# Gate logits of batches 1 to 3 with the gate as stationary weights, then transposed; hit sums in the rounded format

## What was changed

The gate is widened to 128 columns, of which 112 are zeros, on GpSimd at the start of the program. For batches 1 to 3 it becomes the weights and 256 tokens of z the moving operand: four matmuls instead of eight, with logits on partitions. ScalarE copies them from PSUM to SBUF, TensorE transposes them in two steps into the other half of the same bank, and VectorE reads them there. Batch 0 stays as it was. The hit sums of all batches take ones and hits in float32r instead of float32.

```diff
+        gate_wide = sb("gate_wide", [P, KD, P], F32R)
+        gate_r = gate_wide[:, :, 0:2 * E].rearrange("p k (a e) -> p k a e", a=2)
+        turned_logits = sb("turned_logits", [P, N])
...
-        hit = sb("hit", [P, T])
+        hit = sb("hit", [P, T], F32R)
...
+            def make_rounded_ones():
+                pool.wait_ge(ones_ready, 1)
+                nc.gpsimd.tensor_scalar(ones_r[:, :], ones[:, :], 1.0, None, ALU.mult).then_inc(ones_ready, 1)
...
+            def widen_gate():
+                nc.gpsimd.memset(gate_zero[:, :], 0.0).then_inc(gate_zeroed, 1)
+                pool.wait_ge(gate_zeroed, 1)
+                for k in range(KD):
+                    nc.gpsimd.tensor_scalar(gate_wide[:, k, 2 * E:], gate_zero[:, :], 1.0, None,
+                                            ALU.mult).then_inc(gate_zeroed, 1)
...
             make_ident()
+            widen_gate()
+            make_rounded_ones()
             deviation0()
...
+            def copy_logits(b):
+                act.wait_ge(logits_ready, b + 1)
+                if b >= 2:
+                    act.wait_ge(logits_turned, b - 1)
+                nc.scalar.activation(turned_logits[:, :], ps_c[:, 0:N], ACT.Copy).then_inc(logits_copied, 1)
...
             silu(1, 2)
+            copy_logits(1)
             silu(1, 3)
...
             silu(2, 0)
+            copy_logits(2)
             silu(2, 1)
...
             high_g(1, 4)
+            copy_logits(3)
             silu(3, 0)
...
-                dve.wait_ge(logits_ready, b + 1)
-                nc.vector.tensor_reduce(lgx[:, :, 0:E],
-                                        ps_c[:, 0:T * 2 * E].rearrange("p (t a e) -> p t e a", t=T, a=2),
+                if b == 0:
+                    dve.wait_ge(logits_ready, 1)
+                    halves = ps_c[:, 0:T * 2 * E].rearrange("p (t a e) -> p t e a", t=T, a=2)
+                else:
+                    dve.wait_ge(logits_turned, b)
+                    halves = ps_c[:, N:].rearrange("p (t c) -> p t c", t=T)[:, :, 0:2 * E]\
+                        .rearrange("p t (a e) -> p t e a", a=2)
+                nc.vector.tensor_reduce(lgx[:, :, 0:E], halves,
                                         axis=AXIS.X, op=ALU.add).then_inc(lgx_ready, 1)
...
+                if b == 3:
+                    pe.wait_ge(logits_copied, 2)
+                pe.wait_ge(ones_ready, 2)
                 pe.wait_ge(hit_ready, b + 1)
-                nc.tensor.matmul(hits_at(b), ones[:, :], hit[:, :],
+                nc.tensor.matmul(hits_at(b), ones_r[:, :], hit[:, :],
                                  start=True, stop=True).then_inc(hits_ready, 1)
...
+                if b >= 1:
+                    pe.wait_ge(gate_zeroed, 1 + KD)
+                    n = 0
+                    for zz in (z_hi, z_lo):
+                        for k in range(KD):
+                            last = nc.tensor.matmul(ps_c[:, 0:N], gate_wide[:, k, :], zz[b % 2][:, k, :],
+                                                    start=(n == 0), stop=(n == 2 * KD - 1))
+                            n += 1
+                    last.then_inc(logits_ready, 1)
+                    return
...
+            def turn_logits(b):
+                pe.wait_ge(logits_copied, b)
+                if b == 2:
+                    pe.wait_ge(hits_taken, B)
+                for t in range(T):
+                    last = nc.tensor.transpose(ps_c[:, N + t * P:N + (t + 1) * P],
+                                               turned_logits[:, t * P:(t + 1) * P], ident[:, :])
+                last.then_inc(logits_turned, 1)
...
             logits(1)
             transpose_masked(2)
             up(1, 3)
+            turn_logits(1)
             up(1, 4)
...
             transpose_masked(3)
+            turn_logits(2)
             up(2, 2)
...
             up(3, 0)
+            turn_logits(3)
             up(3, 1)
```

More of the change, by code:

```diff
@@ L65, in attention_ffn @@
         gate_sb = sb("gate_sb", [P, KD, E])
-        gate_r = sb("gate_r", [P, KD, 2, E], F32R)
+        gate_wide = sb("gate_wide", [P, KD, P], F32R)
+        gate_zero = sb("gate_zero", [P, P - 2 * E])
+        gate_r = gate_wide[:, :, 0:2 * E].rearrange("p k (a e) -> p k a e", a=2)
+        turned_logits = sb("turned_logits", [P, N])
         up_raw = sb("up_raw", [P, 1 + E, 2, KD, INTER])
@@ L75, in attention_ffn @@
         ones = sb("ones", [P, P])
+        ones_r = sb("ones_r", [P, P], F32R)
         minus_half = sb("minus_half", [P, T])
@@ L208, in attention_ffn @@
         gate_ready = sem("gate_ready")
+        gate_zeroed = sem("gate_zeroed")
         up_hi_ready = sem("up_hi_ready")
@@ L258, in attention_ffn @@
         logits_ready = sem("logits_ready")
+        logits_copied = sem("logits_copied")
+        logits_turned = sem("logits_turned")
         lgx_ready = sem("lgx_ready")
```

## The program it belongs to

```python
k = max(1, int(n * TOP_K_RATIO))
topk_vals = jax.lax.top_k(sim, k)[0]
sparse_mask = (sim >= topk_vals[:, :, -1:]).astype(sim.dtype)
...
xf = x.reshape(-1, DIM)                       # layernorm of the attention step's x
scores = jax.nn.softmax(xf @ gate_w.T, axis=-1)   # 8 experts
weights, idx = jax.lax.top_k(scores, K)           # K = 2
h = jnp.einsum('td,eid->eti', xf, w1)
g = jax.nn.silu(h) * jnp.einsum('td,eid->eti', xf, w3)
eo = jnp.einsum('eti,edi->etd', g, w2)
y = jnp.einsum('etd,te->td', eo, comb)            # comb: the two weights of a token, else 0
z = jax.nn.silu(xf @ ws1.T) * (xf @ ws3.T) @ ws2.T
```

## Where the time went without the edit

| | |
|---|---|
| time, median of 3 runs | 112.49 us (112.23 to 112.84) |
| profiled execution, its own time | 112.34 us |
| its span in the profile | 110.5 us |
| TensorE busy | 104.8 us (95%) |
| VectorE busy | 85.2 us (77%) |
| ScalarE busy | 61.1 us (55%) |
| GpSimd busy | 71.4 us (65%) |
| granted TensorE clock, mean of the span | 0.997 |

### Profiler output for the unedited kernel

The page is one execution under the profiler, slowest core; times in us unless marked ns, Lnnn a source line. Parts: engine busy times, 40 slices in busy tenths (PEclk is TensorE's granted clock), DMA queues, the critical chain, the costliest instruction groups (busy, mean ns, idle before and its releaser), DMA issues.

```text
span 110.5 us, 2444 instructions
## 1 busy us (share of the span) xinstructions
PE 104.8 (95%) x780; PEld 99.2 (90%) x780; DVE 85.2 (77%) x281; ACT 61.1 (55%) x155; POOL 71.4 (65%) x141
## 2 busy tenths in 40 slices
PE   6898699999999999999999999999999999999990
PEld 6776599979999989999999999999999998999890
DVE  6697889999899869989559989982927788293281
ACT  4177999999896779922598054037425060154100
POOL 4056788989888899778899837455092550745700
PEclk9999999999999999999999999999999999999998
DMA  1799997000000084000005401100920036320002
GB/s 42 174 343 299 301 386 236 3 0 0 0 9 0 3 206 173 0 9 0 2 1 181 202 0 39 62 0 13 299 79 3 0 98 228 157 95 0 0 0 95
DMA packets 8158, 10.33 MB, mean 93 GB/s; under 512 B 1936, under 2 KB 6544, under 8 KB 8144
## 3 DMA queue, kind: packets, MB, share of 16 engines
q1 hardware_dynamic: 7776, 10.13, 28.7%
q10 hardware_dynamic: 368, 0.04, 0.3%
HBM read 9.09 MB, written 1.08 MB: 92 GB/s over the span
## 4 chain that ended last, share of the span: by engine, by line
PE 77%; ACT 5%; DVE 5%; DMA 5%; SPq 3%; issue 2%; DVEq 0%
PE ps_h L1436 23%; PE ps_u L1436 22%; PE ps_out L1465 14%; PE ps_out L1467 7%; DMA dn_raw<-in_ws2t 5%; PE ps_c L1383 3%; PE ps_b L1365 2%; PE ps_c L1472 1%; PE ps_b L1472 1%; PE ps_b L1353 1%; ACT up_hi L568 1%; PE ps_h L1403 1%; DVE ps_out L908 1%; DVE up_lo L872 1%; DVE base L1055 1%
## 5 line engine op out<-in xcount | busy, mean ns | idle before, releaser
L465 POOL TENSOR_TENSOR gc<-prod,weights 128x512 f32<-128x512 f32 x16 | 26.7, 1683 | 18.0 <-DMA weights<-gates 8.5
L1465 PE MATMUL ps_out<-dn_both,g_hi 128*128 128x512 f32 x64 | 23.3, 401 | 0.0
L712 ACT ACTIVATE sil<-ps_h 128x512 f32<-128x512 f32 (+1 forms) x20 | 10.7, 547 | 14.1 <-PE ps_h L1436 14.1
L1467 PE MATMUL ps_out<-dn_both,g_lo 128*128 128x256 f32 x64 | 18.0, 281 | 0.0
L723 ACT ACTIVATE g_hi<-gc 128x512 fp32r<-128x512 f32 x16 | 9.7, 629 | 12.6 <-POOL gc L465 12.4
L1304 PE MATMUL ps_u<-ones 128*128 128x128 f32 x100 | 14.2, 293 | 1.0 <-POOL ones L470 1.0
L1152 DVE TENSOR_TENSOR g_lo<-gc,g_hi 128x512 fp32r<-128x512 f32 x16 | 12.4, 790 | 3.0 <-ACT g_hi L723 3.0
L1304 PEld LDWEIGHTS ps_u<-ones 128*128 128x128 f32 x100 | 13.5, 207 | 1.3 <-POOL ones L470 1.0
L1436 PE MATMUL ps_h<-z_hi,up_hi 128*128 128x256 f32 x70 | 14.6, 289 | 0.0
L1465 PEld LDWEIGHTS ps_out<-dn_both,g_hi 128*128 128x128 f32 x64 | 12.0, 188 | 2.5
L1436 PE MATMUL ps_h<-z_lo,up_hi 128*128 128x256 f32 x70 | 14.1, 283 | 0.0
(11 more groups left out here) (219 smaller groups left out, 227.4 us busy)
## 6 DMA issues: line engine op xcount, KB each, us to landing
weights<-gates SPq DMA_DIRECT2D x8, 512.0 KB, 4.4
x_sb<-in_x SPq DMA_DIRECT2D x4, 256.0 KB, 5.9
up_raw<-in_w1t SPq DMA_DIRECT2D x4, 256.0 KB, 5.8
up_raw<-in_w3t SPq DMA_DIRECT2D x4, 256.0 KB, 6.0
dn_raw<-in_w2t SPq DMA_DIRECT2D x4, 256.0 KB, 6.7
out_x<-fin SPq DMA_DIRECT2D x3, 256.0 KB, 2.1
out_x<-fin SPq DMA_DIRECT2D x2, 128.0 KB, 1.7
ctx_sb<-in_ctxT SPq DMA_DIRECT2D x1, 192.0 KB, 4.5
```

The costliest lines, as they stand in the source:

```text
L465: nc.gpsimd.tensor_tensor(gc[k % 2][:, :].rearrange("p (n t q) -> p n t q", n=2, t=T), prod[s][:, :].rearrange("p (n t q) -> p n t q", n=2 ...
L712: nc.scalar.activation(sil[i % 2][:, :w], ps_h[i % 2][:, :w], ACT.Silu).then_inc(silu_ready, 1)
L1465: nc.tensor.matmul(ps_out[:, t, :], g_hi[s][:, tok], dn_both[:, e, :, :].rearrange("p h d -> p (h d)"), start=(s == 0), stop=done, skip_gr ...
L1467: return nc.tensor.matmul(ps_out[:, t, 0:D], g_lo[s][:, tok], dn_hi[:, e, :], start=False, stop=done, skip_group_check=True)
```

## Forecast, written ahead of the run

From about 24 us on, TensorE's issue was taken to bound the kernel: 0.6 us from three batches and 0.1 us for each of two hit sums made 0.8 us, of which about 0.5 us was left: 112.0 us, range 111.3 to 112.9 us.

## On the chip

Slower: a run takes 2.2% more time than it did.

The changed kernel takes 115.07 us (median, 114.68 to 115.92) against 112.48 us (112.21 to 112.95) for the kernel before: 1.022 times as long, 95% interval 1.0185 to 1.026. The whole interval lies above 1, so it is slower, where 112.0 us was forecast. The profiled execution took 115.34 us with a span of 113.5 us, against 112.34 us and 110.5 us.

What follows compares the result with a forecast made beforehand.

Steps and rivals of the forecast that it cites:

- the copies on ScalarE fall into idle time: On ScalarE: the copies of the logits, under 0.5 us each, fall into idle time, as does the widening at the start.
- the routing has slack: In the routing: said to have slack; no size of its own was given.
- The way to the other side: Batch 2's copy, queued behind the silu after the gates, reaches TensorE late and holds the next silu: 0.7 us, 113.2 us.
- The matmul terms: TensorE, per batch: four 256-column matmuls cost 0.47 us, gaining about 0.42 us; two transposes give back 0.22 us.
- The loss of 0.1 us at the change-over: TensorE, logits to up-projection: twelve up-projection matmuls take 1.52 us there, 1.42 us otherwise; counted in the 0.42 us gain.
- the net gain: TensorE, logit matmuls less the added transposes: 0.2 us a batch, 0.6 us for three batches.
- The hit sum in one pass: TensorE hit sums, two records in 0.28 us: one pass saves at most 0.14 us, counted 0.1 us for each of two.
- TensorE alone: Gain summed over TensorE's own work, logits and hit sums, before limits from other engines: 0.8 us.
- The limits elsewhere: Batch 1's gain mostly lost at batch 2's z transposes (ScalarE); batch 3's masks (VectorE) let at most 0.5 us be held.
- the 0.5 us gain of the forecast: Whole kernel: about 0.5 us left of TensorE's 0.8 us after meeting other engines, giving 112.0 us.

## Looking back

### Why the prediction was wrong

**The main cause.** The change gave TensorE a wait that the forecast did not price. The hit sum of batch 3 (the small matmul of the top-k check) writes columns 128 and 129 of the PSUM bank whose columns 0 to 255 now hold the logits of batch 2 until ScalarE has copied them, so it waits for that copy. ScalarE has the copy behind two conversions of gated values and a silu, and the second conversion waits for GpSimd. The logits were ready at 60.40 us, the copy ended at 65.60 us, TensorE came to the hit sum at 63.32 us and stood still for 2.37 us. With the hit sum in another bank, and no such wait, the changed kernel took 112.68 us instead of 115.07 us and was no longer clearly different from the kernel before (ratio 1.0005, 0.997 to 1.004). With the wait kept and only the copy moved ahead of the two conversions, the gap was gone too, and the time was 113.04 us. With nothing but a wait of this length added to the kernel before, the time rose from 112.37 to 116.26 us, more than by the whole change; in its profiled execution a lower TensorE clock behind the gap added to the loss.

**The step that failed.** The forecast said that the copies on ScalarE fall into idle time and that the routing has slack, and so put the waits for them at nothing. For ScalarE and the gates no loss shows, but the question was who waits for a copy. Besides the transposes of the turned logits, the hit sum of the next batch waits for it. That wait stood in the diff as one line, `pe.wait_ge(logits_copied, 2)`, and no term of the forecast's sum prices it: measured, it was 2.37 us. It could have been priced from the trace of before. The first silu of batch 2, behind which the copy was put, started on ScalarE at 64.24 us, and the hit sum ran on TensorE at 62.70 us:

```profile
64.24 0.85 ACT L712 ACTIVATE sil<-ps_h 128x256 f32<-128x256 f32 x2
```

Some 0.4 us of silu and 0.4 us of copy put the copy's end at about 65.0 us, an estimate, 2.3 us after the hit sum was wanted.

**The way to the other side.** The forecast did name the late copy behind the silu as the strongest way to a slower kernel, but at 0.7 us, for 113.2 us, with the copy holding TensorE and the next silu. It does not say which instruction of TensorE would meet the late copy, and does not work out the 0.7 us. The transposes of the logits would not have met it: with the hit sum in another bank the copy was as late, ended at 65.13 us, and these transposes came at 66.26 us. At the hit sum it was late by 2.37 us. And none of this was caught by slack downstream. VectorE reads the hits ahead of its masks, so the masks, too, came later (66.92 instead of 64.47 us).

**The matmul terms.** Four matmuls of 256 columns took 0.47 to 0.48 us instead of 0.79 us, as forecast (0.47 us), and the two transposes 0.21 to 0.22 us, as forecast. The loss of 0.1 us at the change-over from the logits to the next up-projection was expected to vanish; it did not for batches 1 and 2 and did for batch 3. So the net gain was 0.2 us only where batch 3 is concerned (2.30 to 2.11 us from the logits to the second up-projection), and nearer 0.1 us and nothing for batches 2 and 1. The hit sum in one pass shortened the distance from the up-projection before it to the down-projection behind it from 0.37 to 0.27 us once its wait was away, the 0.1 us that was forecast. By the pieces of the chains without the wait, TensorE alone gained about 0.6 us (0.05, 0.09 and 0.20 us for the three batches and 0.12 us for each of two hit sums), where 0.8 us was forecast.

**The limits elsewhere.** That part of the gain would be lost to other engines was right. Without the new wait, TensorE reached the transposes of the masks of batch 3 0.30 us earlier (65.57 instead of 65.87 us), but VectorE's masks ended only at 65.46 us, the weight loads for the transposes stood idle for 0.34 us ahead of them, and 0.69 us instead of 0.44 us passed until the transposes were through. From the start of the up-projections to the end, the changed kernel without the wait was 0.16 us shorter than the kernel before in the profiled executions, and the timed executions show no gain. So even with the wait taken away, the 0.5 us gain of the forecast was not there.

**The start.** In the profiled execution of the changed kernel the first 25 us were 0.8 us slower. GpSimd's new work at the start is not the reason: alone in the kernel before it changed the time by a ratio of 1.0001 (0.998 to 1.003).

### What to carry to other kernels

When a result gets a new reader, list everything that later writes the same PSUM bank, and price each of those waits from where the reader stands in its own engine's order, not from when the data are ready. TensorE, busy for 93% of the span and with work in its order behind the wait, did none of it: it stood still for 2.37 us. And a copy placed behind an instruction that waits for a third engine inherits that wait: here the 3.13 us that ScalarE waited for GpSimd. Giving the hit sum a bank that is idle was worth 2.4 us (115.07 to 112.68 us).

The Trainium skill ("PSUM — Partial Sum Buffer", "PSUM bank collisions raise a hardware error") has PSUM guarded by bank and quadrant rather than by address. No run here shows that rule at work, since the hit sum's two columns lie among the 256 of the logits and the order was needed by address as well. Running without any order, or with the hit sum in columns of the same bank that are free at that time, was not tried.

### What the runs showed of the hardware

With only a wait added to the kernel before, TensorE stood still for 2.30 us, and behind it the granted clock averaged 0.57 over 4 us, in which the down-projections took 1.56 us more: two thirds of the gap's price again. In the profiled execution of the changed kernel a gap of 2.37 us at the same place was followed by a granted clock of 1.00. The kernel alone does not decide between the two: the mean granted clock of an execution was 0.982 to 0.985 in three of the four with the wait alone and 1.000 in the fourth, and 0.982 in one of the six of the changed kernel, its slowest (115.92 us), and 0.997 to 1.000 in the other five (114.68 to 115.34 us). What does decide was not tried. Nor is the lower clock the whole of what the added wait cost beyond its gap, as the execution with a clock of 1.000 still took 115.96 us.
